# Two sets of attention buffers, and the third block's attention begun before the first gated layer

## What was changed

Odd blocks and even blocks from the third on get attention buffers of their own, so that waits for the block before become waits for the block before that. The banks in PSUM are given by block. The third block's rows are loaded third, ahead of the scales and weights; its attention begins on all engines before block 0's `up`. Twelve copies out of PSUM and two of the six flag sums go from ScalarE to VectorE. The four flags become two (w12 with h1, h2 with w3). The last block's norm is computed and stored tile by tile. GpSimd issues its rounded weight loads in another order.

```diff
+        borrowed, odd, even = Lane(), attention_buffers("odd"), attention_buffers("even")
+        first_banks = Banks(F[0], F[1], F[2], (F[3],), (F[0],), F[1], F[3])
+        third_banks = Banks(F[2], F[2], A[2], (F[0], A[2]), (A[3], A[1]), A[0], A[3])
+        other_banks = Banks(A[1], A[1], A[2], (A[3], A[0]), (A[3], A[1]), A[0], A[3])
+        LOW_PARTS = ((0, 3), (3, 6))
+        LOW_ON_DVE = (1, 0, 0, 1, 0, 0)
-        BY_DVE = ((0, 0, 0, 0, 0), (0, 0, 0, 0, 0), (0, 0, 0, 0, 0), (0, 0, 0, 0, 0, 0, 0, 0))
+        BY_DVE = ((0, 0, 1, 1, 0), (0, 0, 0, 1, 1), (0, 0, 1, 1, 1), (0, 0, 1, 1, 1, 1, 0, 1))
...
             load_x(1)
+            load_x(2)
             sp.dma_start(sc[:, :], scales).then_inc(sc_loaded, 16)
...
-            load_x(2)
...
+            round_w12()
             rsqrt(LN_X, 0)
             round_h1()
+            round_h2()
             rsqrt(LN_X, 1)
-            round_w12()
+            rsqrt(LN_X, 2)
...
# ScalarE
             low_sum(2)
+            gT_copy(2)
+            exps(1, 0)
             v_copy(1)
-            exps(1, 0)
-            low_sum(3)
             exps(1, 1)
             x2T_high(0)
+            exps(2, 0)
             pT_copy(1, 0)
             silu(0, 0)
...
             silu(0, 3)
+            exps(2, 1)
             gelu_high(A2, 0, 0)
...
             silu(2, 1)
-            v_copy(3)
+            exps(3, 0)
+            exps(3, 1)
             silu(2, 2)
...
             silu(3, 1)
+            exps(4, 0)
             silu(3, 2)
...
# VectorE
+            def low_sum(n):
+                half_words, loaded = low_half(n)
+                dve.wait_ge(loaded, 16)
+                nc.vector.tensor_reduce(low_sums[:, n:n + 1], half_words, AX, ALU.max).then_inc(low_by_dve, 1)
...
             x_normalised(1)
-            maxima(0, 0)
+            x_normalised(2)
             squared_sums(0)
-            x_statistics(2)
-            w3_diagonal()
+            low_sum(0)
+            w3_row_copy()
+            xT_copy(2)
             attention_out(0)
...
+            maxima(2, 0)
+            copy_flags(0)
+            low_sum(3)
+            x2T_low(0)
+            x_statistics(3)
+            pT_copy(1, 1)
+            v_copy(2)
+            gate(0, 0)
...
-            last_scaled()
-            last_centred()
-            last_out()
+            last_scaled(0)
+            last_scaled(1)
+            last_centred(0)
+            last_out(0)
+            last_centred(1)
+            last_out(1)
...
# TensorE
             def up(b, o):
...
+                    if o == 0:
+                        pe.wait_ge(probs_ready, T0[2] + 2)
+                    elif o == 1:
+                        wait_copied(pe, GT, 2)
...
             probs_transposes(0, 0)
+            x_transposes(2)
             g_projection(1)
             attend(0, 0)
             scores(1, 0)
+            g_projection(2)
+            scores(1, 1)
             v_projection(1)
-            scores(1, 1)
-            w3_broadcast()
+            scores(2, 0)
             sum_flags(0)
-            keep_warm(F[3], 8)
             x2_transposes(0)
             probs_transposes(1, 0)
-            read_flag(W12)
-            read_flag(H1)
+            read_flag(0)
             probs_transposes(1, 1)
+            v_projection(2)
             up(0, 0)
             up(0, 1)
             attend(1, 0)
-            x_transposes(2)
             attend(1, 1)
             up(0, 2)
             up(0, 3)
-            sum_flags(1)
-            g_projection(2)
+            scores(2, 1)
             begin(A1, 0, (0, 1), 3)
...
+            last_down(0, 0)
...
+            last_down(1, 3)
```

More of the change, by code:

```diff
@@ L79, in sandwich_kernel @@
         ones_sq, w3_diag, w3_row = sb("ones_sq", [P, P]), sb("w3_diag", [P, D]), sb("w3_row", [P, D])
[L80 to L83, removed]
+        flags = sb("flags", [1, 2])
+        LOW_PARTS = ((0, 3), (3, 6))
         xs = sb("xs", [P, TILES, D])
@@ L179, in lo_done, with low_half @@
             return a_lo_dve[n], KT * b - sum(on_pool[:b]) + o - on_pool[b] + 1
+        LOW_ON_DVE = (1, 0, 0, 1, 0, 0)
+        def low_half(n):
+            if n < 1:
+                raw, loaded = w12_raw[:, :], w12_loaded
+            elif n < 3:
+                raw, loaded = h1_raw[:, 2 * n - 2:2 * n, :].rearrange("p k o -> p (k o)"), h1_loaded
+            elif n < 5:
+                raw, loaded = h2_raw[:, 2 * n - 6:2 * n - 4, :].rearrange("p k o -> p (k o)"), h2_loaded
+            else:
+                raw, loaded = w3_raw[:, :], w3_loaded
+            return raw.bitcast(mybir.dt.uint16).rearrange("p (n h) -> p n h", h=2)[:, :, 0], loaded
         XT, GT, V, PT = range(4)
-        BY_DVE = ((0, 0, 0, 0, 0), (0, 0, 0, 0, 0), (0, 0, 0, 0, 0), (0, 0, 0, 0, 0, 0, 0, 0))
+        BY_DVE = ((0, 0, 1, 1, 0), (0, 0, 0, 1, 1), (0, 0, 1, 1, 1), (0, 0, 1, 1, 1, 1, 0, 1))
         BY = ((xT_by_act, xT_by_dve), (gT_by_act, gT_by_dve), (v_by_act, v_by_dve), (pT_by_act, pT_by_dve))
@@ L398, in low_sum @@
             def low_sum(n):
[L399 to L412, removed]
+                half_words, loaded = low_half(n)
+                act.wait_ge(loaded, 16)
+                before = sum(not dve_has for dve_has in LOW_ON_DVE[0:n])
+                if before > 0:
+                    act.wait_ge(low_by_act, before)
                 columns = KT * D if n == 5 else 2 * HID
-                low_half = raw.bitcast(mybir.dt.uint16).rearrange("p (n h) -> p n h", h=2)[:, :, 0]
-                nc.scalar.activation(low_bits[:, 0:columns], low_half, ACT.Copy,
-                                     accum_out=low_sums[:, n:n + 1]).then_inc(low_sums_ready, 1)
+                nc.scalar.activation(low_bits[:, 0:columns], half_words, ACT.Copy,
+                                     accum_out=low_sums[:, n:n + 1]).then_inc(low_by_act, 1)
             def qk_copy():
@@ L449, in _ @@
             gelu(A2, 0, 0)
+            gelu(A2, 0, 1)
             gelu_high(A2, 0, 2)
-            gelu(A2, 0, 1)
             gelu(A2, 0, 2)
@@ L483, in _ @@
             gelu_high(A2, 1, 3)
-            gT_copy(3)
             gelu(A2, 1, 3)
             gelu_high(A3, 1, 0)
+            gelu(A3, 1, 0)
             gelu_high(A3, 1, 1)
-            gelu(A3, 1, 0)
+            gelu(A3, 1, 1)
             x2T_high(2)
-            gelu(A3, 1, 1)
+            y_normalised(0)
             gelu_high(A3, 1, 2)
@@ L530, in _ @@
             silu(3, 3)
-            exps(4, 0)
             gelu_high(A2, 3, 0)
             gelu_high(A2, 3, 1)
+            gelu(A2, 3, 0)
             gelu_high(A2, 3, 2)
-            pT_copy(4, 0)
-            gelu(A2, 3, 0)
             gelu(A2, 3, 1)
+            gelu(A2, 3, 2)
             gelu_high(A2, 3, 3)
-            gelu(A2, 3, 2)
             gelu(A2, 3, 3)
@@ L556, in _ @@
             gelu_high(A2, 4, 0)
+            gelu(A2, 4, 0)
             gelu_high(A2, 4, 1)
-            gelu(A2, 4, 0)
             gelu(A2, 4, 1)
@@ L647, in attention_out @@
                 dve.wait_ge(o_in_psum, G0[b + 1])
-                statistics(b, LN_O, lambda t: lane(b).o_bank[:, t * D:(t + 1) * D])
+                statistics(b, LN_O, lambda t: banks(b).o[:, t * D:(t + 1) * D])
                 dve.wait_ge(sums_ready, b + 1)
@@ L655, in x1_block @@
                     n = T0[b] + t
[L656 removed]
+                    last = nc.vector.scalar_tensor_tensor(x1[:, n, :], banks(b).o[:, t * D:(t + 1) * D], rstd[:, LN_O, n:n + 1],
                                                           xs[:, n, :], ALU.mult, ALU.add)
@@ L706, in shift_x1, with last_scaled @@
                     nc.vector.tensor_scalar(x1[:, t, :], x1[:, t, :], o_shift[:, t:t + 1], None, ALU.subtract).then_inc(x1_shifted, 1)
-            def last_centred():
-                for t in range(SIZES[LAST]):
-                    n = T0[LAST] + t
-                    last = nc.vector.tensor_scalar(outs[:, n, :], y_n[:, t, :], mv[:, LN_Y, n, 0:1], None, ALU.subtract)
-                last.then_inc(y_centred, 1)
-            def last_out():
-                dve.wait_ge(rstd_ready[LN_Y], BLOCKS)
-                dve.wait_ge(y_centred, 1)
-                dve.wait_ge(x1_shifted, SIZES[LAST])
-                for n in range(T0[LAST], T0[BLOCKS]):
-                    last = nc.vector.scalar_tensor_tensor(outs[:, n, :], outs[:, n, :], rstd[:, LN_Y, n:n + 1], x1[:, n, :],
-                                                          ALU.mult, ALU.add)
-                last.then_inc(last_ready, 1)
+            def last_scaled(t):
+                n = T0[LAST] + t
+                dve.wait_ge(y_in_psum, LAST + t + 1)
+                dve.wait_ge(w3_row_ready, 1)
+                link(nc.vector.tensor_tensor(xn2[:, t, :], last_bank(t)[:, 0:D], w3_row[:, :], ALU.mult))
+                link(nc.vector.bn_stats(stats[:, LN_Y, n, :], xn2[:, t, :]))
+                link(nc.vector.bn_aggr(mv[:, LN_Y, n, :], stats[:, LN_Y, n, :]))
```

(161 more changed lines are left out.)

295 lines of the change are left out of this document (138 added, 157 removed).

## What the kernel has to compute

```python
def _L0_attn_ref(x, W_qkv):
    q, k, v = ...                       # x @ W_qkv.T, split in three
    attn = softmax((q * DIM ** -0.5) @ k.T)
    return attn @ v

def _L0_ffn_ref(x, ...):                # _tlin(x, w, s) = (x @ w.T) * s
    h = silu(_tlin(x, w1_w, w1_s)) * _tlin(x, w2_w, w2_s)     # 128 -> 512
    h = gelu(_tlin(h, h1_w, h1_s))                            # 512 -> 512, exact gelu
    h = gelu(_tlin(h, h2_w, h2_s))                            # 512 -> 512
    return _tlin(h, w3_w, w3_s)                               # 512 -> 128

x = x + layernorm(attn(layernorm(x)))
x = x + layernorm(ffn(layernorm(x)))
```

## Baseline

| what | value |
|---|---|
| median of 3 runs | 140.79 us (140.31 to 141.52) |
| the profiled execution's own time | 140.26 us |
| its span in the profile | 138.5 us |
| TensorE (PE) busy | 128.6 us, 93% |
| ScalarE (ACT) busy | 103.2 us, 75% |
| VectorE (DVE) busy | 96.9 us, 70% |
| GpSimd (POOL) busy | 28.6 us, 21% |
| TensorE busy from 8 to 21 us | 4.99 of 5, 4.00 of 4, 2.09 of 4 us |
| TensorE busy from 37 to 79 us | 14.00, 14.00 and 13.99 of 14 us each |
| longest wait of VectorE for TensorE | 4.3 us, once, at the last norm |
| DMA | 8.28 MB; 351 to 393 GB/s from 7 to 21 us |

### One profiled run, no edit

How to read it: one execution, slowest core, us unless ns; L and a number is a source line. 1 busy time by engine, 2 the same in 40 slices (tenths; PEclk the granted TensorE clock), 3 DMA queues, 4 the chain that set the end, 5 groups by cost and what they waited for, 6 DMA issues and landing times.

```text
span 138.5 us, 2420 instructions
## 1 busy us (share of the span) xinstructions
PE 128.6 (93%) x721; PEld 103.2 (75%) x721; DVE 96.9 (70%) x335; ACT 103.2 (75%) x201; POOL 28.6 (21%) x38
## 2 busy tenths in 40 slices
PE   6999949999999999999999999999999999889950
PEld 3677738698988797578878888886787878579940
DVE  1644884999589967835799676875995487798242
ACT  3168879956978889549778996688695978977810
POOL 3440440213400024400000252520002053003301
PEclk9999999999999999999999999999999999999999
DMA  4899992000020000000000010100000002000021
GB/s 107 262 351 380 393 392 76 0 5 2 1 75 5 0 5 2 0 0 0 5 0 0 5 40 0 64 12 5 0 2 0 0 5 76 0 5 0 7 76 38
DMA packets 5200, 8.28 MB, mean 60 GB/s; under 512 B 448, under 2 KB 2624, under 8 KB 5184
## 3 DMA queue, kind: packets, MB, share of 16 engines
q1 hardware_dynamic: 3840, 5.19, 11.3%
q0 software_dynamic: 1344, 2.88, 6.5%
HBM read 7.02 MB, written 1.05 MB: 58 GB/s over the span
## 4 chain that ended last, share of the span: by engine, by line
PE 56%; DVE 13%; issue 9%; DMA 6%; POOL 6%; ACT 5%; SPq 2%; POOLq 1%; DVEq 0%; ACTq 0%
PE F L1066 16%; PE F L1072 16%; DMA xs<-x 6%; PE F L1030 5%; PE F L1033 5%; POOL rstd L272 5%; PE A L968 3%; DVE stats L586 3%; PE A L998 2%; DVE act_full L678 2%; POOL outs L285 2%; DVE a_lo L582 2%; PE A L1005 1%; DVE xn L599 1%; DVE mv L589 1%
## 5 line engine op out<-in xcount | busy, mean ns | idle before, releaser
L272 POOL TENSOR_TENSOR rstd<-ve,minus_half 128x4 f32<-128x4 f32 (+1 forms) x20 | 19.6, 983 | 103.9 <-DVE ve L593 77.7
L1066 PE MATMUL F<-a_hi,h_hi 128*128 128x512 f32 (+1 forms) x160 | 38.2, 360 | 0.4 <-DVE act_full L678 0.4
L1072 PE MATMUL F<-a_lo,h_hi 128*128 128x512 f32 (+1 forms) x160 | 37.5, 355 | 0.0
L582 DVE TENSOR_TENSOR a_lo<-act_full,a_hi 128x512 fp32r<-128x512 f32 (+1 forms) x56 | 31.7, 591 | 4.1 <-ACT act_full L372 3.5
L1072 PEld LDWEIGHTS F<-a_lo,h_hi 128*128 128x128 f32 x160 | 26.3, 188 | 5.9 <-DVE a_lo L582 2.1
L380 ACT ACTIVATE a_hi<-F,sc 128x512 fp32r<-128x512 f32 (+1 forms) x36 | 21.9, 625 | 11.3 <-PE F L1072 11.2
L1066 PEld LDWEIGHTS F<-a_hi,h_hi 128*128 128x128 f32 x160 | 26.1, 189 | 5.5 <-DVE act_full L678 1.4
L372 ACT ACTIVATE act_full<-F,sc 128x512 f32<-128x512 f32 (+1 forms) x40 | 23.7, 620 | 0.5 <-PE F L1072 0.5
L678 DVE SCALAR_TENSOR_TENSOR act_full<-F,sc,silu 128x512 f32<-128x512 f32 (+1 forms) x20 | 12.5, 640 | 5.3 <-ACT silu L364 5.3
L364 ACT ACTIVATE silu<-F,sc 128x512 f32<-128x512 f32 (+1 forms) x20 | 11.6, 601 | 4.0 <-PE F L1033 3.8
L1030 PE MATMUL F<-x2T_hi,w_hi 128*128 128x512 f32 (+1 forms) x40 | 11.9, 378 | 0.6 <-DVE act_full L678 0.4
(11 more groups left out here) (107 smaller groups left out, 178.7 us busy)
## 6 DMA issues: line engine op xcount, KB each, us to landing
h_raw<-h SPq DMA_DIRECT2D x2, 1024.0 KB, 10.8
h_hi<-h POOLq DMA_DIRECT2D x2, 1024.0 KB, 9.1
xs<-x SPq DMA_DIRECT2D x3, 256.0 KB, 8.9
out<-outs SPq DMA_DIRECT2D x3, 256.0 KB, 2.1
w_raw<-w SPq DMA_DIRECT2D x1, 512.0 KB, 4.6
w_hi<-w POOLq DMA_DIRECT2D x1, 512.0 KB, 10.5
xs<-x SPq DMA_DIRECT2D x2, 128.0 KB, 7.3
w_raw<-w SPq DMA_DIRECT2D x1, 256.0 KB, 14.1
```

The costliest lines, as they stand in the source:

```text
L272: nc.gpsimd.tensor_tensor(rstd[:, ln, tiles(b)], ve[:, ln, tiles(b)], minus_half[:, 0:SIZES[b]], ALU.pow).then_inc(rstd_ready[ln], 1)
L582: nc.vector.tensor_tensor(dst, full, hi.bitcast(f32), ALU.subtract).then_inc(done, 1)
L1066: nc.tensor.matmul(out, terms[k][0], terms[k][2], start=(k == 0), stop=False)
L1072: last = [nc.tensor.matmul(out, terms[k][0], terms[k][3], start=False, stop=(k == KT - 1)) for out, terms in groups]
```

## Timing with the edit

Faster: a run takes 2.7% less time than it did.

The changed kernel takes 137.90 us (median of 4 executions, 136.94 to 140.32); the kernel before took 141.16 us (median of 4, 140.31 to 142.06). The ratio is 0.9733, with a 95% interval of 0.9681 to 0.9784: 2.7% faster. The ratio leaves out one execution of the four, at 140.32 us, whose granted clock was 0.965; the medians count it.

What follows compares the result with a forecast made beforehand. TensorE was taken to bound the kernel from block 0's gated layer: start, TensorE work and tail. Savings 2.6 - 0.4 - 0.9 + 0.9 = 2.2 us, perhaps 0.3 more, gave 138.3 us, range 136.0 to 140.9.

Steps and rivals of the forecast that it cites:

- TensorE sets the pace from the first gated product on: From block 0's gated layer, TensorE is busy in all but about 1.4 of the 112 us between 21 and 133 us.
- Both score products and the value projection go from the crowded stretch into the thin one before 21 us: Third block's attention: moving these products earlier takes 0.86 + 0.86 + 0.89 = 2.6 us out of TensorE's full stretch.
- the crowded stretch: TensorE's nearly full time between 21 and 133 us, expected to lose 2.6 us of the third block's products.
- The chain to the gated layer stood behind the load of the third block's rows: Before 21.1 us: block 0's attention chain waited for this 8.92 us load, so loading earlier would help it.
- The start comes 0.4 us later at most: Block 0's gated layer: added VectorE work and block 2's exponentials delay its start by at most 0.4 us, despite the earlier load.
- 0.9 us lost in front of the second hidden layer through one more table load: Between block 0's silu and gelu: one more 1.28 us table load, of which about 0.9 us reaches TensorE.
- The tail gives 0.9 us: Last norm: half of the 0.49 us scaling, the statistics and the 0.61 us final operation goes, about 0.9 us.
- Later blocks might give 0.3 us: Later blocks: twelve copies moved to VectorE might save 0.3 us more.
- The way in which it could have become slower: Blocks 2 and 3: two more silu loads, 1.28 us each, a later start and loaded VectorE cost 4 us, 142.5 us total.
- the two terms for it: Early losses: 0.4 us for the later gated start and 0.9 us for the table load before the second hidden layer.
- the main term: Third block's two score products and value projection leaving TensorE's full stretch: 2.6 us saved.

## Review

### Why the prediction was right, and where it missed

The main cause of the measured outcome is the third block's attention, begun before the first gated layer. It takes two score products and a value projection, 2.6 us by the trace before, out of a stretch in which TensorE has nothing free. The first score product now runs at 18.32 us, where TensorE in the kernel before had multiplied zeros (1.05 us from 16.41 us) and then waited 1.37 us. The value projection runs at 21.62 us, right ahead of the gated layer. The second score product runs at 26.28 us, where the block's g projection had been, which moved to 15.71 us. With the third block's attention put back, and its copies with it, the stretch from the first hidden product to the last layer's first product went from 100.70 to 103.55 us, against 104.01 us in the kernel before: 2.85 of 3.31 us. The two sets of buffers have no gain of their own here; by the order of the queues they are what lets the third block start while the second still holds its buffers, which was argued and not run.

Point by point:

- That TensorE sets the pace from the first gated product on, and that the time is the start, its work and the tail: this held in the main from the first hidden product on. The differences between the traces are +0.20 us up to that product, +1.48 us in block 0's first hidden layer, -3.26 us from there to block 1's second hidden layer, -1.53 us from there to the last layer and -0.29 us in the tail. They add up to the 3.4 us by which the span fell. Between the first gated and the first hidden product TensorE did not set the pace, as the start of the gated layer shows below.
- "Both score products and the value projection go from the crowded stretch into the thin one before 21 us": right in what leaves, 2.66 us in the one place where the products had stood. Only the first score product came to lie before 21 us.
- "The chain to the gated layer stood behind the load of the third block's rows": half right. The load did hold VectorE, but with the load moved alone VectorE's wait went and the gated layer still began at 21.54 us instead of 21.12. ScalarE waited for the second hidden layer's weights in front of a flag sum, 1.72 us there and 1.50 us in the kernel before already, so a second chain ended about as late as the one that the prediction followed.
- "The start comes 0.4 us later at most": the first gated product came 1.31 us later. Block 0's last low part, on which it waits, began 0.84 us later, and the rest is the value projection ahead of it on TensorE, which the sum had not counted there. It hardly counted in the time, because the first hidden product, which needs gates from ScalarE and VectorE, came only 0.20 us later. The forecast watched an event that did not set the time.
- "0.9 us lost in front of the second hidden layer through one more table load": this step failed. The load was there, 1.28 us, and ScalarE still waited for TensorE afterwards, as its rows in the changed kernel show (table load for the exponentials, the exponentials, table load for gelu, first gelu):

```profile
26.97 1.28 ACT L358 ACT_TABLE_LOAD   x1
28.54 0.47 ACT L358 ACTIVATE probs_even<-A,neg_max 128x256 f32<-128x256 f32 x1 [0.29 <-DVE neg_max L643]
...
29.58 1.28 ACT L409 ACT_TABLE_LOAD   x1
31.05 0.84 ACT L409 ACTIVATE a_hi<-F,sc 128x256 fp32r<-128x256 f32 x2 [0.19 <-PE F L1108]
```

  The loss came one layer earlier and through another engine: 1.48 us in the first hidden layer. About 1.3 us of it are waits for VectorE's low parts: the first low products start 1.67 us after the high ones instead of 0.89 us, and take 1.21 instead of 0.72 us to the next start. The second flag product now stands in this layer too. The Trainium skill, page "ScalarE: Activation LUTs", section "What ACT_TABLE_LOAD costs", gives about 1283 ns for the load and about 1380 ns more for a drain at every switch. The trace agrees on the load, 1283 ns each time; of a gap ahead of it the rows show 0.1 us in all seven silu loads together.
- "The tail gives 0.9 us": mis-sized, it gave 0.29 us between the traces and 0.23 us with the old tail put back. VectorE began 0.73 us sooner (1.25 instead of 1.98 us after the last layer's first product), but had to run its chain of small steps twice, one tile after the other, and from its first step to its last it took 3.60 us instead of 2.93 us. So its last step ended only 0.06 us sooner, and the other 0.23 us lie behind it, up to the end of the span. Half the tiles in a step did not make a chain of half the length.
- "Later blocks might give 0.3 us": mis-sized, and the step behind it failed, that TensorE's busy share leaves next to nothing to gain there. They gave 1.53 us from block 1's second hidden layer on, and about 2.0 us with the fourth block's g projection counted in the same place in both kernels. Before, TensorE was busy for 75.36 of the 76.25 us of that stretch, but its weight loads waited 2.8 us in it for VectorE's low parts. In the changed kernel they waited 0.5 us (two rows before, one after: what waited for what, us in total, times, longest):

```profile
PEld F L1072 <- DVE a_lo L582: 1.9, 6, 0.5
PEld A L1072 <- DVE a_lo L582: 0.9, 3, 0.4
...
PEld F L1108 <- DVE a_lo L587: 0.5, 2, 0.3
```

  Such a wait lies hidden in the busy time: six low products that take 1.40 us elsewhere took 1.84 us from start to start in the kernel before (from 56.98 us), with two of these waits, 0.33 and 0.30 us, among them (TensorE's rows there: the g projection, the six high products, the six low ones and the next piece):

```profile
54.71 1.02 PE L941 MATMUL A<-xT,qk 128*128 128x512 f32 x2
55.17 1.97 PE L1066 MATMUL F<-a_hi,h_hi 128*128 128x512 f32 x6
56.98 1.85 PE L1072 MATMUL F<-a_lo,h_hi 128*128 128x512 f32 x6
58.82 1.10 PE L1005 MATMUL A<-ident,xn 128*128 128x128 f32 x4
```

  The Trainium skill, in "Perfetto Trace Analysis", section "Tensor Engine Instruction (MATMUL, LD_WEIGHTS)", says that the end of a TensorE record is computed, not observed. The trace fits that: the records of an undisturbed group of six last 1.56 us, and the next group starts 1.40 us after it. Starts can mislead too. The six high products ahead of those low ones took 1.81 us from start to start, and that was no wait: the g projection ahead of them takes 0.86 us, and their first record starts 0.46 us after its own.

  With seven of the later copies put back on ScalarE the waits for low parts stayed at 0.5 us; with the same copies moved to VectorE alone in the kernel before, with its old orders, they were 2.1 us. So they went with the changed kernel's orders and not with the copies. That their fall is the whole of this gain is not shown, and which of the new orders did it stays open. The copies matter in another way: moved alone they made the old orders 0.89 us longer in the stretch from the first hidden product to the last layer, and put back on ScalarE they made the new orders 3.52 us longer.
- The way in which it could have become slower, two more silu loads that open gaps of 4 us: the loads came, seven instead of five, the gaps did not. With the seven copies put back on ScalarE beside them they did, 3.19 us in four waits.

The time came within the range and near its middle, but through terms that missed both ways. The sum was 2.5 us less and the spans differ by 3.4 us: the early loss was 0.4 us larger than the two terms for it and the tail 0.6 us smaller, the crowded stretch 0.2 us and the later blocks 1.7 us better (with the g projection counted in the same place). That the total came so near is in part luck; that the main term had its size is not.

### What to carry to other kernels

Where one engine is full for most of the time, look for its thin stretch and ask which later work could run there; the gain is the length of the moved work, less what it delays on the helpers' queues in its new place, and that loss turns up where the full engine next waits for a helper, not where the new instruction stands. An assignment of copies to engines is good or bad only together with an order: test both together. Do not read a pipelined engine's waits from its busy share: look at the waits of its weight loads and at the distances between starts of like instructions, and check what ran ahead of the first of them.

### What the runs showed of the hardware that was not expected

The load of the scales, 8.5 KB, kept VectorE waiting 1.66 and 1.58 us in two executions and 2.86 and 2.82 us in two others whose loads were issued alike. With this load issued ahead of the third block's rows VectorE did not wait for it, and the first gated product came 0.18 us earlier.

In the kernel before, with only the third block's rows loaded earlier, TensorE's clock fell once. Two windows (busy time of each engine, then the granted clock):

```profile
16.00:20.00 4.00, 2.79 (x23) 1.85 (x22) 3.28 (x14) 2.28 (x8) 1.80 (x3) 1.00 1.14 395
20.00:24.00 4.00, 3.23 (x16) 3.21 (x17) 1.27 (x5) 3.97 (x10) 0.00 (x0) 0.57 0.56 157
```

A mean of 0.57 means that most of that window was at the lower of the two levels, 1.2 instead of 2.4 GHz. An idle time of TensorE of 1.51 us, up to 20.77 us, lies at its start; in the kernel before TensorE was busy 2.48 of the 4 us from 16 to 20 us and the clock stayed at 1.00.

In the tail of the changed kernel the first tile's final operation began at 132.17 us, when GpSimd ended the second tile's power, though the first tile's had ended at 131.22 us; with the third block's attention put back late it ran while the second power was under way. What held it is open.
